# Two-layer graph network on one core: layer 0's node sums in two column halves, and a picked tile for every chunk

## What was changed

Layer 0's sums take the one-hots as weights and `prod` as the moving operand: 64 columns (the first component, and one more window that is not used) into PSUM partitions 0 to 63, the 63 columns of the other three components into partitions 64 to 126. The sums come out node by feature, so ScalarE copies them to SBUF, TensorE transposes them (two a chunk), and ScalarE copies them again. The window goes from 24 to 21 nodes, in both layers. Both chunks of a pair are picked, one pair ahead, with 256 columns; pairs 2 to 48 are picked (before, one chunk in 45 pairs); the product with `lin1` goes to the bank of the hidden layer.

```diff
-WIN = 24
+WIN = 21
+COLS = 64
-UNPICKED = 2
-PICKED0 = PAIRS - 1 - 2 * UNPICKED
+UNPICKED = 1
+FIRST_PICK0 = 2
+PICKED0 = PAIRS - FIRST_PICK0 - 2 * UNPICKED
@@ GpSimd
                     for k in range(GOT):
-                        gather(p0, table0, q * GOT + k, k, PICK_T if k % 2 else TILES, r)
+                        gather(p0, table0, q * GOT + k, k, PICK_T, r)
@@ ScalarE
+            def copy_sums_w(i, r):
+                act.wait_ge(p0.agg_done, chunks_done(i, r))
+                nc.scalar.activation(sums_w[0:TOP, :, :],
+                                     psum[0:TOP, AGG0, 0:H * 128].rearrange("p (h f) -> p h f", h=H),
+                                     ACT.Copy).then_inc(sums_w_copied, 1)
+            def copy_sums0(i, s, r):
+                act.wait_ge(sums_turned, chunks_done(i, r))
+                turned_ = psum[:, AGG0, TURNED_AT:TURNED_AT + H * 128].rearrange("p (h c) -> p h c", h=H)
+                nc.scalar.activation(p0.sums[:, 0:3, s, :, :].rearrange("p n h w -> p h n w"),
+                                     turned_[:, :, COLS:TOP].rearrange("p h (n w) -> p h n w", w=WIN), ACT.Copy)
+                nc.scalar.activation(p0.sums[:, 3, s, :, :], turned_[:, :, 0:WIN],
+                                     ACT.Copy).then_inc(p0.sums_copied, 1)
@@ VectorE, a pair
-                    edges0(m * 2, 0, m, k, q, r)
+                    edges0(m * 2, 0, m, k, q, r, pick=pick)
                     if columns:
-                        source_columns(p0, q + 1, 0, r)
+                        source_columns(p0, m + 2, 0, r)
                     edges0(m * 2 + 1, 1, m, k + 1, q, r, pick=pick)
                     if columns:
-                        source_columns(p0, q + 1, 1, r)
+                        source_columns(p0, m + 2, 1, r)
@@ TensorE, sums0
                 for h in range(H):
-                    for a, q0, qn, to in ((128, 1, 3, 0), (0, 0, COEF, 3)):
-                        o = (h * SUMS0 + to) * WIN
-                        for k in range(K):
-                            t = h * K + k
-                            c = (t * COEF + q0) * WIN
-                            last = nc.tensor.matmul(psum[:, AGG0, o:o + qn * WIN], prod[:, s, t, a:a + 128],
-                                                    oc[:, s, c:c + qn * WIN], start=(k == 0), stop=(k == K - 1))
+                    for k in range(K):
+                        t = h * K + k
+                        c = t * COEF * WIN
+                        nc.tensor.matmul(psum[0:COLS, AGG0, h * 128:(h + 1) * 128], oc[:, s, c:c + COLS],
+                                         prod[:, s, t, 0:128], start=(k == 0), stop=(k == K - 1))
+                        last = nc.tensor.matmul(psum[COLS:TOP, AGG0, h * 128:(h + 1) * 128],
+                                                oc[:, s, c + WIN:c + COEF * WIN], prod[:, s, t, 128:256],
+                                                start=(k == 0), stop=(k == K - 1))
                 if picked_pair is not None:
                     pe.wait_ge(p0.pickT_copied, picks(p0, picked_pair, r))
-                    last = nc.tensor.matmul(psum[:, AGG0, ROWS_AT:ROWS_AT + FEAT], pickT[:, 0:128], lin1[:, :],
-                                            start=True, stop=True)
+                    pe.wait_ge(silu_done, chunks_done(i + 2, r))
+                    for n in range(2):
+                        last = nc.tensor.matmul(psum[:, HID_BANK, n * FEAT:(n + 1) * FEAT],
+                                                pickT[:, 128 * n:128 * (n + 1)], lin1[:, :], start=True, stop=True)
                 last.then_inc(p0.agg_done, 1)
+            def turn_sums(i, r):
+                pe.wait_ge(sums_w_copied, chunks_done(i, r))
+                for h in range(H):
+                    last = nc.tensor.transpose(psum[:, AGG0, TURNED_AT + h * 128:TURNED_AT + h * 128 + TOP],
+                                               sums_w[0:TOP, h, :], ident[0:TOP, 0:TOP])
+                last.then_inc(sums_turned, 1)
@@ TensorE, the even and the odd chunk of a pair
                     edge_weights(m * 2, 0, r, True)
+                    turn_sums(m * 2 - 2, r)
                     hidden(m * 2 + 1, 1, r)
                     if picks:
                         for n in range(2):
-                            pick(p0, m, n, 0, PICK_AT, r, (128 * odd_pair, 128, r * (QUADS - UNPICKED) + q))
-                    sums0(m * 2 - 1, 1, r, True, m if picks else None)
+                            pick(p0, m + 1, n, 0, PICK_AT, r, (0, 256, picks_before(p0, m + 1, r)))
+                    sums0(m * 2 - 1, 1, r, True, m + 1 if picks else None)
...
                     edge_weights(m * 2 + 1, 1, r, True)
+                    turn_sums(m * 2 - 1, r)
+                    if picked_pair is not None:
+                        pe.wait_ge(p0.picked_in, picks(p0, picked_pair, r))
+                    hidden(m * 2 + 2, 0, r)
                     if q is not None:
                         outputs(p0, COEF, lin2, q, r)
-                    hidden(m * 2 + 2, 0, r)
                     sums0(m * 2, 0, r, True)
```

More of the change, by code:

```diff
@@ L47 @@
 WINDOWS = -(-NODES // WIN)
+assert 3 * WIN <= COLS
 ACC_N = NODES + WIN - 1
 COEF = 4
-SUMS0 = 3 + COEF
 PICK_T = TILES - 1
@@ L173, in gnn_two_layers @@
         sums = sb("sums", [128, BASES * 2 * H * WIN], FP32)
+        sums_w = sb("sums_w", [2 * COLS, H, 128], FP32)
         sel_c = sb("sel_c", [CHUNKS, GOT, 32], BF16)
@@ L189, in gnn_two_layers @@
         dst_hi = rows2[:, 1024:2048]
-        et_i = rows2[:, 2048:3072].bitcast(I32)
+        et_i = got[0:CHUNKS, :, :, :].rearrange("c a t f -> c (a t f)")[:, 0:1024].bitcast(I32)
         psum = ctx.enter_context(nc.psum_tensor("psum", [128, 8, 512], FP32))
@@ L209, in gnn_two_layers @@
         lin2_ready = sem("lin2_ready")
+        sums_w_copied = sem("sums_w_copied")
+        sums_turned = sem("sums_turned")
         tp_done = sem("tp_done")
@@ L294, in gnn_two_layers @@
         OUT_BANK = 7
+        LAST_PICKING = QUADS - 1 - UNPICKED
+        assert UNPICKED == 1 and FIRST_PICK0 == 2
         PICK_BANK = 6
         PICK_AT = 256
-        ROWS_AT = H * SUMS0 * WIN
-        assert ROWS_AT + FEAT <= 512
+        TURNED_AT = H * 128
+        HID_BANK = 1
+        TOP = COLS + 3 * WIN
         IN_BANKS = ((0, 3), (3, 2))
@@ L323, in tiles_in0 @@
         def tiles_in0(k, q, r):
-            if k % 2 == 0:
-                return 16 * TILES * quad_uses(k, q, r)
-            first = k == 1
+            every = PICK_T * (QUADS + (k == 0)) + 1 + UNPICKED + (k == 0)
             last = max(q + 1 - (QUADS - UNPICKED), 0) if isinstance(q, int) else 0
-            return 16 * (r * (PICK_T * QUADS + first + UNPICKED) + PICK_T * (q + 1) + first + last)
+            return 16 * (r * every + PICK_T * (q + 1) + 1 + last)
         def tiles_in(k, q, r):
@@ L337, in picks_before @@
         def picks_before(p, m, r):
-            return r * PAIRS + m if p is p1 else r * PICKED0 + m - 1
+            return r * PAIRS + m if p is p1 else r * PICKED0 + m - FIRST_PICK0
         def picks(p, m, r):
@@ L515, in gather_pass0 @@
                 gather(p0, table0, 2, 2, TILES, r)
-                gather(p0, table0, 3, 3, PICK_T, r)
+                gather(p0, table0, 3, 3, TILES, r)
                 with pool.Fori(1, QUADS - UNPICKED) as q:
                     for k in range(GOT):
-                        gather(p0, table0, q * GOT + k, k, PICK_T if k % 2 else TILES, r)
-                with pool.Fori(QUADS - UNPICKED, QUADS) as q:
+                        gather(p0, table0, q * GOT + k, k, PICK_T, r)
+                for q in range(QUADS - UNPICKED, QUADS):
                     for k in range(GOT):
@@ L523, in gather_pass0 @@
                 gather(p0, table0, LAST, 0, TILES, r)
+            pool.wait_ge(cast, 3)
             pool.wait_ge(n0.stored[0], MOVED * 3)
@@ L597, in take_list, with copy_sums1 @@
                                      ACT.Copy).then_inc(p.idx_ready, 1)
[L599 to L605, removed]
+            def copy_sums_w(i, r):
[10 more added lines that the diff above has]
+                                     ACT.Copy).then_inc(p0.sums_copied, 1)
+            def copy_sums1(bank, i, s, r):
+                act.wait_ge(p1.agg_done, chunks_done(i, r))
+                nc.scalar.activation(p1.sums[:, :, s, :, :].rearrange("p n h w -> p h n w"),
+                                     psum[:, bank, 0:H * BASES * WIN]
+                                     .rearrange("p (h n w) -> p h n w", h=H, n=BASES),
+                                     ACT.Copy).then_inc(p1.sums_copied, 1)
             root(n0, 0)
@@ L637, in place_lin2, with hidden @@
                     place(i, 1 + i, None, lin2_b, LIN2_SCALE * INV_SQRT3)
-            def hidden(i, s, r):
+            def hidden(i, s, r, turned_chunk=None):
                 act.wait_ge(xT_done, chunks_done(i, r))
@@ L643, in hidden @@
                                      ACT.Copy).then_inc(xT_copied, 1)
```

(93 more changed lines are left out.)

1 line of the change is left out of this document (removed).

## The computation

```python
h = relu(layernorm(x))
# layer 0: s, v = h @ lin1 (32 scalars, 32 vectors of 3); w0..w3 = silu(ea8 @ fc1) @ fc2 for every edge
se, ve = s[src], v[src];  es, ev = ea4[:, :1], ea4[:, 1:4]
mid_scal = [w0*se*es,  w3*(ve . ev)/sqrt(3)]
mid_vec  = [(w1*se) x ev,  (w2*es) x ve]
x = x + segment_sum([mid_scal, mid_vec], dst) @ lin2 / 4
h = relu(layernorm(x))
# layer 1: 8 bases
x = x + relu(segment_sum(edge_weight * sum_b w_comp[etype, b] * (h[src] @ weight[b]), dst) + bias)
```

## Baseline

| what | value |
|---|---|
| median of 3 runs | 2085.31 us (2082.36 to 2095.71) |
| the profiled execution: span | 2086.8 us |
| TensorE busy | 1765.5 us (85%) |
| VectorE busy | 1134.8 us (54%) |
| GpSimd busy | 1556.1 us (75%) |
| ScalarE busy | 302.0 us (14%) |
| chain that ended last | GpSimd 67% (all of it the gathers of L507), issue 22%, TensorE 5% |
| layer 0, 200 to 1050 us: TensorE busy | 760.38 of 850.00 us, mean granted clock 0.93 |
| layer 1, 1100 to 1900 us: TensorE busy | 655.15 of 800.00 us, mean granted clock 0.92 |

### Its profile

How to read it: one execution, slowest core, us unless ns; L and a number is a source line. 1 busy time by engine, 2 the same in 40 slices (tenths; PEclk the granted TensorE clock), 3 DMA queues, 4 the chain that set the end, 5 groups by cost and what they waited for, 6 DMA issues and landing times.

```text
span 2086.8 us, 39931 instructions
## 1 busy us (share of the span) xinstructions
PE 1765.5 (85%) x13490; PEld 1596.4 (77%) x13490; DVE 1134.8 (54%) x3436; ACT 302.0 (14%) x1006; POOL 1556.1 (75%) x1498
## 2 busy tenths in 40 slices
PE   5999989999999899998588888878888788888885
PEld 4988888888888888887477777767777677777775
DVE  5665565555555655544466554655555465555552
ACT  5111111111111111111311010110101101010111
POOL 5777777777777777777277777777777777777774
PEclk8899999999999999998689999999999999999997
DMA  6222222222222222222111111111111111111112
GB/s 188 58 58 56 56 57 57 56 57 57 57 56 56 58 57 57 57 56 57 49 47 47 45 44 47 44 45 47 45 45 44 47 47 45 45 44 46 46 47 59
DMA packets 117944, 114.03 MB, mean 55 GB/s; under 512 B 80182, under 2 KB 93834, under 8 KB 117774
## 3 DMA queue, kind: packets, MB, share of 16 engines
q0 software_dynamic: 47072, 96.50, 16.0%
q1 hardware_dynamic: 70830, 17.01, 3.9%
HBM read 108.57 MB, written 4.83 MB: 54 GB/s over the span
## 4 chain that ended last, share of the span: by engine, by line
POOL 67%; issue 22%; PE 5%; DVE 2%; DMA 2%; POOLq 1%; ACT 1%; SPq 0%; DVEq 0%; ACTq 0%
POOL got L507 67%; PE psum L1186 1%; PE psum L1204 1%; DMA got<-table,idx_c 1%; PE psum L1335 1%; DMA table<-rows_out 0%; PE psum L1160 0%; DVE prod L947 0%; PE psum L1220 0%; DMA xs<-in_x 0%; DVE stats L786 0%; ACT hn L563 0%; DVE is_src L919 0%; PE psum L1169 0%; DVE xs L1016 0%
## 5 line engine op out<-in xcount | busy, mean ns | idle before, releaser
L507 POOL DMA_INDIRECT got<-table,idx_c x1471 | 1541.2, 1048 | 496.7 <-issue 445.5
L1335 PE MATMUL psum<-oc,got 128*128 128x192 f32 x1416 | 321.1, 390 | 183.3 <-DMA got<-table,idx_c 183.3
L1186 PE MATMUL psum<-is_src,table 125*128 125x256 f16 (+1 forms) x4750 | 453.8, 259 | 6.9 <-DVE is_src L919 6.9
L1335 PEld LDWEIGHTS psum<-oc,got 128*128 128x128 f32 x1416 | 284.8, 228 | 201.2 <-issue 183.0
L1186 PEld LDWEIGHTS psum<-is_src,table 125*128 125x128 f16 x4750 | 399.4, 104 | 48.6 <-issue 12.0
L947 DVE TENSOR_TENSOR prod<-psum,got 128x512 f32<-128x512 f32 x404 | 250.8, 683 | 313.8 <-DMA got<-table,idx_c 313.8
L1204 PE MATMUL psum<-oc,prod 128*128 128x72 f32 (+1 forms) x3232 | 397.3, 283 | 0.6 <-DVE prod L947 0.6
L1204 PEld LDWEIGHTS psum<-oc,prod 128*128 128x128 f32 x3232 | 383.0, 198 | 7.9 <-DVE prod L947 0.9
L919 DVE TENSOR_SCALAR is_src<-src_b,node_id 125x256 f16 (+1 forms) x1825 | 373.7, 295 | 0.0
L1169 PE MATMUL psum<-fc_bd,hid 128*128 128x256 f32 x808 | 201.2, 394 | 0.3 <-ACT hid L645 0.3
L875 DVE TENSOR_TENSOR onehot<-rel_t,iota_w 128x192 f32<-128x192 f32 x202 | 71.3, 353 | 236.9 <-PE psum L1335 223.7
(11 more groups left out here) (99 smaller groups left out, 848.5 us busy)
## 6 DMA issues: line engine op xcount, KB each, us to landing
got<-table,idx_c POOLq DMA_INDIRECT x1471, 2.5
src_b<-src_row SPq DMA_DIRECT2D x1, 3232.0 KB
ea_c<-in_edge_attr SPq DMA_DIRECT2D x100, 32.0 KB
ea_c<-in_edge_attr SPq DMA_DIRECT2D x101, 16.0 KB
xs<-in_x SPq DMA_DIRECT2D x5, 280.0 KB
table<-rows_out SPq DMA_DIRECT2D x5, 280.0 KB
table<-hn SPq DMA_DIRECT2D x5, 280.0 KB
out<-hn SPq DMA_DIRECT2D x5, 280.0 KB
```

The lines of the kernel that those rows point to most:

```text
L507: pool.indirect_dma_start(out=got[:, k, t, :], out_offset=None, in_=table, in_offset=bass.IndirectOffsetOnAxis(ap=idx_c[:, k, t:t + 1], ax ...
L1186: last = nc.tensor.matmul(psum[:, bank, at:at + cols], table_16[:, b, part, :], is_src[:, b, c:c + cols], start=(b == 0 and part == 0), st ...
L1335: last = nc.tensor.matmul(psum[:, 4 + s, h * n:(h + 1) * n], rows_, oc[:, s, t * n:(t + 1) * n], start=(k == 0), stop=(k == K - 1))
```

## On the chip

The edit saved 5.3% of the run time.

| | before | changed |
|---|---|---|
| median | 2087.82 us (4 runs, 2082.36 to 2095.71) | 1978.68 us (4 runs, 1972.09 to 1987.75) |
| ratio, 95% interval | 1 | 0.9468 (0.9434 to 0.9502) |
| the profiled execution: span | 2086.8 us | 1985.9 us |
| layer 0: first gather's start to last gather's end | 970.1 us, 763 gathers | 920.9 us, 716 gathers |
| layer 1: the same | 1018.8 us, 708 gathers | 967.6 us, 708 gathers |

The last two lines are read off GpSimd's timeline. Together they hold 100.4 us of the 100.9 us between the two spans: 49.2 us in layer 0 and 51.2 us in layer 1, in which not one gather was removed. The profiled execution after is the longest of its four; the other three were 7.0 to 15.6 us shorter. Layer 0 has 47 gathers fewer because 92 tiles are picked instead of 45, two in each of 46 pairs (2 to 47, not 2 to 48).

What follows compares the result with a forecast made beforehand. GpSimd's gathers were taken to set the pace, with TensorE having to fit beside them in layer 0. Some 35 us saved in layer 0 and about 22 us in layer 1, together 57 us, gave 2028 us, range 1998 to 2085.

Steps and rivals of the forecast that it cites:

- 18.4 us a pair, some 35 us saved: Layer 0: 14 gathers instead of 15 take 17.8 us; with little slack for TensorE's waits, 18.4 us expected, some 35 us saved.
- 0.6 us a pair on waits of TensorE: Layer 0: allowance above the gathers' 17.8 us a pair, since TensorE had almost no slack for its waits; 18.4 us expected.
- 17 us of work for TensorE: Layer 0 after the change: TensorE's work a pair, from 17.1 us before, with wider picks, transposes, second lin1 product, shorter sums.
- 8.6 us a pair for the node sums: Layer 0 before the change, on TensorE: 64 records a pair at 135 ns, 8.6 us.
- The wider picks: Layer 0, TensorE: picking with 256 columns instead of 128 costs 118 ns a matmul instead of 70, 2.4 us more.
- The halves overlap in fp32: Layer 0 node sums: column halves overlap as layer 1's four column groups do, so sums fall to about 5 us a pair.
- The rival, halves that run one after the other: Layer 0: TensorE needs 20.7 us, some 21.5 with waits; kernel about 2175 us; slower by over 1% given 0.14.
- an eighth less of the product: Layer 1: windows of 21 shorten the 1.76 us one-hot product, saving 0.22 us a chunk, about 22 us over 101 chunks.
- The bursts of source comparisons do not stretch the gathers: Layer 0: doubling the source comparisons is harmless to the gathers; no cost was given.

## Afterwards

### Why the prediction was wrong

The forecast was 2028 us (1998 to 2085), 57 us less. The kernel came to 1978.68 us, a ratio of 0.9468 (0.9434 to 0.9502). Its direction held, and so did its mechanism in layer 0; in layer 1 it had half of the mechanism. Both terms of its sum were too small: 35 us against 49.2 in layer 0, 22 us against 51.2 in layer 1.

**The main cause.** GpSimd's stream of indirect gathers sets the end of both layers, before and after. In layer 0 there are 47 fewer of them, and TensorE has the room for it (17.2 us of work in a pair of 18.0): the gathers run for 920.9 us instead of 970.1. In layer 1 each became cheaper, 1.445 to 1.366 us: a gather that begins within VectorE's wide one-hot product ends 0.82 us after it, the product became 0.20 us shorter, and the next gather now begins 0.70 us behind the product's start instead of 0.37. Layer 1's gathers run for 967.6 us instead of 1018.8. With the window alone at 21 the kernel took 2036.14 us (ratio 0.9738), and its layer 1 957.3 us: half of the gain is the window's.

**Layer 0: 18.4 us a pair, some 35 us saved. Too small, a mis-sized term.** The pair took 14 x 1.285 = 18.0 us, GpSimd's own pace, and the layer saved 49.2 us. The forecast had put 0.6 us a pair on waits of TensorE that never reached GpSimd. Its 17 us of work for TensorE were right: 572.83 of 600.00 us between 200 and 800 us, or 17.2 us a pair. That it came out so is in part luck: three readings were off in ways that nearly cancel. It took 17.1 us for the kernel before from a stretch that runs past the last gather of layer 0 at 1006 us; between 200 and 800 us it is 17.7 us. And it had 8.6 us a pair for the node sums, from two groups whose busy times overlap; on the timeline a chunk's sums took 3.76 to 3.81 us, 7.6 us a pair, and 3.9 us after, where it had 5. The wider picks cost 2.1 us more, 113 ns a matmul instead of 70, where it had 2.4. With the even chunks' tile gathered again (46 gathers) and all else kept, layer 0 lengthened by 60.1 us (2043.72 us in all): no part of the removed gathers was hidden.

**The halves overlap in fp32, as told from four bf16 column groups. Right.** A chunk's 32 records take 1.96 us instead of 3.76, a record of either half starting every 0.11 us. With the sums put back over the full array and both tiles still picked, the kernel took 2042.82 us, GpSimd waited 54.6 us in 450 for its lists, and layer 0 was no faster than before the change (977.5 us against 970.1). With the halves kept and the second tile's gathers put back, it was no faster either (981.0 us). The halves and the second pick pay only together. The Trainium skill's page "TensorEngine Tiling (Array Packing)", section "Overview", gives up to 2 times for a dimension of 64 or less; the trace has 3.76 / 1.96 = 1.9.

**The rival, halves that run one after the other, some 21.5 us a pair. It did not happen, and no run shows its price.** The nearest is the kernel with the sums over the full array, at 19.7 us a pair. It has none of the transposes, which take 0.8 us a pair in the changed kernel (19.1 us for 25 pairs), so the 20.7 us of work in this rival come to 19.9 and were about right. What the forecast added on top for waits was not there: TensorE was busy for 800.00 of 800.00 us between 200 and 1000 us, at a granted clock of 1.00, the upper level of 2.4 GHz. Halves that ran one after the other would move 128 columns in each matmul where the full array moves 84 or 63, and could cost more; that was not tried.

**Layer 1: an eighth less of the product, about 22 us. The step that failed most.** The length was about right, 1.758 to 1.559 us, 20 us over 101 chunks; 51.2 us came. The forecast counted the shorter length alone and took where the product lies against the gathers as given. The cost of one product to the gathers is its length, less the time from its start to the next gather's start, less 0.12 us. That time was 0.37 us on average before and 0.70 us after; the stretch per product fell from 1.27 to 0.71 us, of which 0.20 is length. With the product alone narrowed and TensorE's sums kept wide, layer 1 fell by 42.0 us; with the sums alone narrowed and the product kept at 1.76 us, by 26.4 us, the next gather then 0.57 us behind; with an operation of 0.48 us moved ahead of the product and nothing shortened, by 13.0 us (ratio 0.9941, 0.9915 to 0.9967). What stays open is why the loop settles where it does: the products are released by matmuls that wait for gathers, so a shift of one moves the others, and the last of these runs was expected to bring 40 to 75 us.

The Trainium skill's "SBUF — State Buffer", section "Who interferes with whom", says that a VectorE instruction with two SBUF inputs contends with a GpSimd instruction that reads SBUF, and that the order of issue decides which of two contending instructions blocks. This trace agrees where the product comes first. Where the gather does, neither waits: between 1100 and 1900 us of the kernel before, 42 products began with a gather under way, all took 1.76 us, and those gathers took 0.94 to 0.95 us. The measurement decides, and it fits a gather that reads its list only at its very start; no run here shows that reading itself.

**The bursts of source comparisons do not stretch the gathers, so doubling them is harmless. Nearly.** Between 200 and 850 us of layer 0, the gathers begun within a comparison lost 2.7 us in all before and 7.1 us after (against 0.94 us each). Those begun within layer 0's own one-hot product lost 6.0 us before and 11.0 us after, although it had become shorter. Together they lengthened the mean gather of this stretch from 966 to 983 ns, and over the layer the dearer gathers took back 10.6 us of what the removed ones gave. The forecast had nothing for it.

### What to carry to other kernels

Where one engine's steady stream of instructions is the bound, first take what it is worth per instruction, and then look for the other engine's operation that stretches it: its price is not its length but what of it is left when the next instruction of the stream begins, and that moves with every change to the loop, so give it a range of its own and not a share of its length. Two changes that pay nothing alone can pay fully together when one frees the engine that the other needs; price them as one. And read how full an engine is inside the stage alone, from a stretch that ends before the stage does: here a stretch that ran 44 us past the layer's last gather made 17.7 us a pair look like 17.1.

### What the runs showed of the hardware that was not expected

- A gather (indirect DMA issued by GpSimd) begun within a VectorE product of two SBUF inputs ends 0.82 us behind it, to 0.01 us, whether the product takes 1.56 or 1.76 us; one already under way is not touched, nor is the product, and one that begins within 0.04 us of the product's start goes undelayed (25 of 25; from 0.05 us on all are delayed). Bursts of 12 or 13 fp16 comparisons with one tensor input stretch it little: in layer 1, gathers begun in them take 0.94 to 1.07 us (10th to 90th percentile).
- fp32 matmuls in two column halves of 64 and 63 with 128 moving columns start in pairs every 0.11 us, in one PSUM bank.
- In layer 0, 200 to 800 us, TensorE's mean granted clock was 0.97 with the engine busy for 93% (before) and 1.00 with 95% (after); with the sums over the full array, busy for 800.00 of 800.00 us, it was 1.00.
